# Softmax sums packed and spread by 0/1 matmuls in a four-stage graph network

### What does this kernel compute?

```python
# stage 2 (layer 0)
logits = jnp.einsum('bhqd,bhkd->bhqk', q, k) / np.sqrt(DK)
logits = logits + jnp.log(jnp.clip(adj, ADJ_MIN, None))[:, None, :, :]
attn = jax.nn.softmax(logits, axis=-1)
out = jnp.einsum('bhqk,bhkd->bhqd', attn, v)
out = out.transpose(0, 2, 1, 3).reshape(b, n, d)
out = out @ Wo.T + bo
return _layer_norm(x + out, gamma, beta)
...
# stage 3 (layer 1)
logits = logits + (2.0 * adj - 1.0)
weights = jax.nn.softmax(logits, axis=-1)
weights = weights * (0.25 + 0.75 * adj)
weights = weights / jnp.maximum(weights.sum(axis=-1, keepdims=True), 1e-06)
attended = jnp.einsum('bhnm,bhmd->bhnd', weights, v)
...
hidden = hidden + attended @ Wo + bo
h2 = _layernorm(hidden, g2, b2)
ff = jax.nn.gelu(h2 @ Wf1 + bf1, approximate=False) @ Wf2 + bf2
return hidden + ff
```

### What was edited?

The DMA now moves one sum row per half instead of 32 and folds its 512 values into four rows of 128 (`sums`), so that four heads lie in 16 rows per half and are inverted by one instruction. Matmuls with a matrix of zeros and ones (`sel`) spread the inverses over 32 rows per head in PSUM, and VectorE multiplies `o_t` by them. The last head's product has the same form as the others; its output is multiplied by the last 32 rows of the output weights apart, unnormalised, in units `z2`/`z3` whose extra column is the node's sum, and added to the residual scaled by that sum's reciprocal. The output product runs by halves of the nodes. `sums_t` is gone, and the split parts of heads 4 to 7 move to slots 2 and 3 of the ring, with a new wait on ScalarE. Part of the next graph's first products (`proj0`), the mask exponentials and the mask multiplications change place.

```diff
+SPREAD_AT = (H - 2, 6)
+Q = 4
...
-        parts = [region_p[:, 0:2 * N].bitcast(BF16).rearrange("p (s n) -> p s n", s=4),
-                 sums_t[:, :, :].rearrange("p c n -> p (c n)").bitcast(BF16).rearrange("p (s n) -> p s n", s=4)]
+        parts = [region_p[:, 2 * N * g:2 * N * (g + 1)].bitcast(BF16).rearrange("p (s n) -> p s n", s=4) for g in range(C)]
...
                         for c in range(2):
+                            row, at = 2 * DK * c + DK, 2 * DK * c + Q * (h % 4)
+                            sp.dma_start(sums[at:at + Q, g, :], o_raw[h % 2][row:row + 1, :]).then_inc(o_moved[h % 2], 16)
+                        for c in range(2):
                             cut = slice(c * HALF, (c + 1) * HALF)
-                            for dst, at in ((o_t, 2 * DK * c), (sums_t, 2 * DK * c + DK)):
-                                sp.dma_start(dst[r:r + DK, g, cut], o_raw[h % 2][at:at + DK, :])\
-                                  .then_inc(o_moved[h % 2], 16)
+                            sp.dma_start(o_t[r:r + DK, g, cut], o_raw[h % 2][2 * DK * c:2 * DK * c + DK, :])\
+                              .then_inc(o_moved[h % 2], 16)
...
+            def output_products(b, layer, n):
+
+                for half in range(2):
+                    pe.wait_ge(o_normal, b * 8 + layer * 4 + 3 + half)
+                    for i in (2 * half, 2 * half + 1):
+                        bank = free_bank("o" + n, i)
+                        for j in range(2):
+                            t = 2 * i + j
+                            nc.tensor.matmul(ps[:, bank, j * D:(j + 1) * D], y_tile(0, t), w["o" + n][:, 0, :],
+                                             start=True, stop=False)
+                            last = nc.tensor.matmul(ps[:, bank, j * D:(j + 1) * D], y_t[0:P - DK, 1, t * P:(t + 1) * P],
+                                                    w["o" + n][0:P - DK, 1, :], start=False, stop=True)
+                        last.then_inc(lin_done, 1)
+                    if half == 0:
+                        pe.wait_ge(o_out, att(b, layer, (0, H - 1), 1, 1))
+                    rows_in = slice(2 * DK * half, 2 * DK * (half + 1))
+                    for t in range(4 * half, 4 * half + 4):
+                        bank = free_bank("z" + n, t)
+                        nc.tensor.matmul(ps[:, bank, 0:D + 1], o_raw[1][rows_in, t % 4 * P:(t % 4 + 1) * P],
+                                         w_last[rows_in, layer, :], start=True, stop=True).then_inc(lin_done, 1)
+
+            def spread(b, layer, g):
+
+                pe.wait_ge(inverted, b * 4 + layer * 2 + g + 1)
+                for c in range(2):
+                    wait_bank(b, layer, ("spread", g, c))
+                for k in range(Q):
+                    for c in range(2):
+                        rows_in = slice(2 * DK * c, 2 * DK * c + 4 * Q)
+                        last = nc.tensor.matmul(ps[:, BANKS["spread", g, c], k * P:(k + 1) * P], sel[rows_in, k, :],
+                                                sums[rows_in, g, :], start=True, stop=True)
+                last.then_inc(spread_done, 1)
...
+                        if layer:
+                            next_values(b, range(4 + 2 * half, 6 + 2 * half))
...
                     heads(b, layer, "v" + n)
+                    output_products(b, layer, n)
                     if layer == 0:
-
-                        pe.wait_ge(max_done, att(b, 0, (0, H), T, 0))
                         next_keys(b)
-                    output_products(b, layer, "o" + n)
-                    if layer == 0:
-                        next_values(b)
+                        next_values(b, range(4))
...
+                    if (h, t) == (0, 2):
+
+                        for later_head in range(4, H):
+                            act.wait_ge(aug_loaded[later_head], b * AUG_COUNT + 16 * AUG_DMAS * (layer + 1))
                     for c in range(2):
                         act.wait_ge(st_done, att(b, layer, (0, h), 2 * T, 2 * t + c + 1))
...
+            def invert_sums(g):
+
+                return nc.vector.reciprocal(sums[:, g, :], sums[:, g, :])
+
+            def normalize_heads(b, layer, g):
+
+                dve.wait_ge(spread_done, b * 4 + layer * 2 + g + 1)
                 rows_in = slice(0, P if g == 0 else P - DK)
-                return nc.vector.reciprocal(sums_t[rows_in, g, cut], sums_t[rows_in, g, cut])
-
-            def last_head(b, layer):
...
+                    nc.vector.tensor_tensor(o_t[rows_in, g, cut], o_t[rows_in, g, cut], ps[rows_in, BANKS["spread", g, c], :],
+                                            ALU.mult).then_inc(o_normal, 1)
+
+            def add_products(b, layer, i):
+
+                n = "23"[layer]
+                if i % 2 == 0:
+                    for j in (i, i + 1):
+                        part = y[:, 2 * j:2 * j + 2, :]
+                        nc.vector.tensor_tensor(part, unit("o" + n, j).rearrange("p (t d) -> p t d", t=2),
+                                                part, ALU.add).then_inc(dve_emptied, 1)
+                wait_lin(dve, b, "z" + n, 2 * i + 1)
+                bank = bank_of("z" + n, 2 * i)
+                then(nc.vector.reciprocal(rden[:, 2 * i:2 * i + 2].rearrange("p (t a) -> p t a", a=1),
+                                          ps[:, bank:bank + 2, D:D + 1]))
+                wait_emptied(dve, b, "o" + n, i)
+                for t in (2 * i, 2 * i + 1):
+                    nc.vector.scalar_tensor_tensor(y[:, t, :], ps[:, bank + t % 2, 0:D], rden[:, t:t + 1],
+                                                   y[:, t, :], ALU.mult, ALU.add).then_inc(dve_emptied, 1)
+                wait_emptied(dve, b, "z" + n, 2 * i + 1)
...
-                    heads_moved(b, layer, 0)
-                    head(b, layer, H - 2, invert_quarter)
-
-                    nc.vector.tensor_tensor(o_t[:, 0, :], o_t[:, 0, :], sums_t[:, 0, :], ALU.mult)\
-                      .then_inc(o_normal, 1)
-                    def invert_half(t):
-                        if t == 5:
+                    def first_sums(t):
+
+                        if t == 3:
+                            heads_moved(b, layer, 0)
+                            invert_sums(0).then_inc(inverted, 1)
+                        if t == 6:
+                            normalize_heads(b, layer, 0)
+
+                    def second_sums(t):
+
+                        if t == 6:
                             heads_moved(b, layer, 1)
...
+                            invert_sums(1).then_inc(inverted, 1)
+                        if layer == 0 and t in EARLY_MASKS:
+                            make_mask3(b, EARLY_MASKS[t])
+
+                    head(b, layer, H - 2, first_sums)
+                    head(b, layer, H - 1, second_sums)
+                    normalize_heads(b, layer, 1)
```

More of the change, by code:

```diff
@@ L81, in bank_plan @@
                 order.append(("rows", h + 1))
+            if (h, t) == SPREAD_AT:
+                order += [("spread", 0, 0), ("spread", 0, 1)]
             order += [("scores", h, t, 0), ("scores", h, t, 1)]
+    order += [("spread", 1, 0), ("spread", 1, 1)]
     banks, previous, user, taken = {}, {}, {}, {SCORE_BANKS: 0, LATE_BANKS: 0}
@@ L138, in bank_of @@
         return LIN_BANKS + 2 + i % 2
+    if name in ("o2", "o3"):
+        return i
+    if name in ("z2", "z3"):
+        return LIN_BANKS + i % 4
     return PLACE[(name, i)] % LIN_BANKS + (LIN_BANKS if name in UPPER else 0)
-CONSTS = 7
+CONSTS = 10
 NORM_ORDER = [(0, 0, 0), (0, 1, 0), (0, 2, 0), (0, 0, 1), (0, 1, 1), (0, 3, 0), (0, 2, 1), (0, 3, 1),
@@ L211, in build @@
         o_raw = [sb(f"o_raw{i}", [P, HALF]) for i in range(2)]
+        sums = sb("sums", [P, C, P])
+        sel = sb("sel", [P, Q, P])
+        w_last = sb("w_last", [P, 2, D + 1])
         row_max_bf = [sb(f"row_max_bf{i}", [P, T], BF16) for i in range(2)]
@@ L445, in _ @@
             load(wq1_t, tiled("L1_WqT"))
-            for key, name in (("k1", "L1_WkT"), ("c1", "L1_gnn_Wc"),
+            load(wk1_t, tiled("L1_WkT"))
+            for key, name in (("c1", "L1_gnn_Wc"),
                               ("q2", "L2_WqT"), ("k2", "L2_WkT"), ("v2", "L2_WvT"),
@@ L449, in _ @@
                 load(w[key][:, :, :], tiled(name))
+            sp.wait_ge(last_zero, 1)
+            for i, name in enumerate(("L2_WoT", "L3_gnn_Wo")):
+                for c in range(2):
+                    load(w_last[2 * DK * c:2 * DK * c + DK, i, 0:D], a[name][D - DK:D, :])
             load(wf1[:, :, :], tiled("L3_gnn_Wf1"))
@@ L504, in graph @@
                         if h == H - 1:
+                            sp.wait_ge(o_out, att(b, layer, (0, h), 1, 1))
                             sp.sem_inc(o_moved[1], 64)
@@ L654, in wait_bank @@
                         pe.wait_ge(max_done, att(b, layer, (0, 0), T, FIRST_TILES))
+                elif before[0] == "spread":
+                    pe.wait_ge(o_normal, b * 8 + layer * 4 + 2 * before[1] + before[2] + 1)
                 elif before[0] == "rows":
```

(100 more changed lines are left out.)

56 lines of the change are left out of this document (23 added, 33 removed).

### What does the profiler show before the change?

One profiled execution on the slowest core, in us unless ns is written; L12 is line 12 of the kernel. 1 busy time (PEld: TensorE's weight loads), 2 busy tenths in 40 slices (PEclk: granted clock), 3 DMA queues, 4 the chain that ended last, 5 costly groups with the idle time before them and its releaser, 6 DMA issues. The chain is left out here.

```text
span 4405.9 us, 69070 instructions
## 1 busy us (share of the span) xinstructions
PE 4008.1 (91%) x21040; PEld 2132.4 (48%) x21040; DVE 3064.9 (70%) x5088; ACT 2175.0 (49%) x3830; POOL 1921.0 (44%) x1064
## 2 busy tenths in 40 slices
PE   7998999989999889998899898998989989899898
PEld 5534365343753437533375334743347433474334
DVE  3797737977379764797647976479755787557884
ACT  3365533655336553365534655246543466435563
POOL 1174702756026550365503655036540466404562
PEclk9999999999999999999999999999999999999999
DMA  3201102011020110201102011120111201111010
GB/s 108 75 20 34 51 16 73 18 35 51 25 66 16 37 49 30 61 16 37 48 30 62 14 39 49 32 58 13 39 49 37 54 13 40 51 37 51 10 42 15
DMA packets 106283, 176.52 MB, mean 40 GB/s; under 512 B 27296, under 2 KB 50336, under 8 KB 105888
## 3 DMA queue, kind: packets, MB, share of 16 engines
q1 hardware_dynamic: 105888, 171.69, 13.6%
HBM read 83.12 MB, written 8.39 MB: 21 GB/s over the span
## 5 line engine op out<-in xcount | busy, mean ns | idle before, releaser
L1485 POOL TENSOR_TENSOR region_p<-region_p,mask 128x1024 f32<-128x1024 f32 x608 | 1448.2, 2397 | 387.6 <-ACT region_p L947 385.4
L1226 DVE TENSOR_REDUCE row_max_bf<-ps 128x1 bf16<-128x1024 f32 x832 | 1012.2, 1221 | 143.0 <-PE ps L703 129.9
L734 PE MATMUL ps<-region_p,shelf 128*64 128x512 f32 x3584 | 926.8, 596 | 0.1
L947 ACT ACTIVATE region_p<-ps 128x512 f32<-128x512 f32 x1216 | 664.8, 595 | 437.8 <-PE ps L675 437.6
L675 PE MATMUL ps<-region_q,region_k 97*64 97x512 bf16 x4096 | 665.4, 386 | 45.1 <-DVE region_p L1212 44.6
L703 PE MATMUL ps<-region_k,region_q 96*64 96x512 bf16 x3712 | 580.0, 383 | 14.5 <-DVE row_max_bf L1222 14.5
L1212 DVE TENSOR_TENSOR region_p<-ps,mask 128x512 f32<-128x512 f32 x832 | 529.9, 680 | 36.3 <-ACT ps L943 35.8
L1495 POOL TENSOR_TENSOR rstd<-var_eps,minus_half 128x2 f32<-128x2 f32 (+1 forms) x160 | 116.6, 729 | 982.6 <-DVE var_eps L1157 982.6
L943 ACT ACTIVATE ps<-ps 128x512 f32<-128x512 f32 x832 | 446.1, 581 | 139.8 <-PE ps L675 133.2
L675 PEld LDWEIGHTS ps<-region_q,region_k 97*64 97x64 bf16 x4096 | 223.0, 109 | 455.4 <-DVE region_p L1212 206.0
L703 PEld LDWEIGHTS ps<-region_k,region_q 96*64 96x64 bf16 x3712 | 202.1, 110 | 451.5 <-issue 406.1
(11 more groups left out here) (160 smaller groups left out, 5255.9 us busy)
## 6 DMA issues: line engine op xcount, KB each, us to landing
mask<-in_adj SPq DMA_DIRECT2D x64, 512.0 KB, 7.4
mask<-in_adj_t SPq DMA_DIRECT2D x64, 512.0 KB, 3.5
y_t<-o_raw SPq DMA_DIRECT2D x224, 64.0 KB, 2.0
sums_t<-o_raw SPq DMA_DIRECT2D x224, 64.0 KB, 2.0
region_q<-region_p SPq DMA_DIRECT2D x192, 64.0 KB, 2.0
region_k<-region_p SPq DMA_DIRECT2D x192, 64.0 KB, 2.0
region_q<-sums_t SPq DMA_DIRECT2D x192, 64.0 KB, 2.0
region_k<-sums_t SPq DMA_DIRECT2D x192, 64.0 KB, 2.0
```

The source lines that it names most:

```text
L734: last = nc.tensor.matmul(ps[64 * c:64 * c + 64, VALUE_BANK, :], values_and_one, probs[:, t % RING, c * HALF:(c + 1) * HALF], start=(t == ...
L947: nc.scalar.activation(probs[:, t % RING, c * HALF:(c + 1) * HALF], scores_t, ACT.Exp, scale=DK ** -0.5).then_inc(exp_done, 1)
L1226: nc.vector.tensor_reduce(row_max_bf[i][:, t:t + 1], flat[:, pair_of(h[1], t) * HALF:(pair_of(h[1], t) + 2) * HALF], AX.X, ALU.max)\
L1485: nc.gpsimd.tensor_tensor(p, p, mask[:, t, :], ALU.mult).then_inc(masked_pool, 1)
```

### How long did it take before?

| | before |
|---|---|
| median of 3 runs | 4409.37 us |
| the profiled execution, span | 4405.9 us |
| PE busy | 4008.1 us, 91% |
| DVE busy | 3064.9 us, 70% |
| ACT busy | 2175.0 us, 49% |
| POOL busy | 1921.0 us, 44% |
| granted clock of TensorE | tenths 9 (90% or more) in all 40 slices |
| L1177, DVE inversions of `sums_t` | 96 of mean 2262 ns, 215.2 us busy |
| L1183, DVE inversion of the last head's sums | one per layer, 3.36 us in the two shown in the trace |

### What happened to the run time?

New time over old: 1.0516, so slower.

| | before | after |
|---|---|---|
| median, us | 4411.53 (4 runs, 4402.8 to 4414.69) | 4638.57 (4 runs, 4636.37 to 4639.86) |
| ratio to before | | 1.0516, 95% interval 1.0503 to 1.053 |
| the profiled execution, span | 4405.9 us | 4637.3 us |
| mean granted clock of TensorE | 0.970 | 0.949 |
| DVE busy | 3064.9 us | 2909.7 us |

The kernel became slower by 227 us, 5.2%, though VectorE has 155 us less to do.

The account below looks back on a forecast made before the run. VectorE and GpSimd were taken to set the pace where a layer ends, ScalarE's wait for copies to stop the engines where it starts. 4409 + 150 - 120 gave about 4435 us, expected between 4360 and 4485.

Parts of the forecast that it names:

- 150 us lost where heads begin: At each layer's start ScalarE waits for copies of heads 4 to 7: 9.3 us per layer, 150 us in all.
- 120 us won where layers end: In heads 6 and 7 and the tails: 8 us for one layer, 7 for the other, 120 us in all.
- a hole which stops the whole pipeline: Before head 0's tile 2 exponential: ScalarE's hole of 9.5 us also stops TensorE, with three score banks, and VectorE.
- The 4 us per layer in heads 6 and 7: In a layer's last two heads: about 4 us won, as GpSimd then works without gaps.
- The tails: From last mask to first output unit: 3 to 6 us won, 1 to 3 given back by reciprocal and scaled additions.
- The other way that the prediction named: Queues absorb 3 us of each hole, tails and last two heads win 10 us per layer: 4349 us; no chance given.
- VectorE's inversion time goes away: At the layer ends: the change takes about 15 us of inversion per layer from VectorE.

Follow-up runs that it names:

- five repaired forms: Kernel after with: wait narrowed, 4583.29 us; own memory for parts, 4475.68; both, 4423.42; both plus first spread later, 4368.75; then second spread moved too, 4348.25.

### Why was the prediction wrong?

The forecast was 4435 us, a small loss, as the balance of 150 us lost where heads begin and 120 us won where layers end (its own terms add to 4439). The kernel took 4638.57 us, above the upper bound of 4485 us. Of the 200 us between, about 10 belong to the loss where heads begin, 52 to 55 to a wait that the sum did not have, and 135 to the gain, which was a loss of 15.

**The main cause of the loss is the buffer change.** The split parts of heads 4 to 7 were put into two slots of the probability ring, so ScalarE must hold the exponential of head 0's third tile until SyncE has copied them all. Put into the kernel before by itself, this costs 160 us (4568.56 against 4408.83 us); taken out of the kernel after, it gives 163 us back (4475.68 against 4638.57 us). ScalarE's wait is seen 16 times, 137.7 us in all.

**That the buffer makes a hole which stops the whole pipeline was right, and nearly so its size.** The prediction took 9.3 us per layer, as a wait of 9.5 us, less 1.2 us caught up, and as much again for a slower clock; 10.0 us were measured. The wait itself is 8.6 us in the mean, and the rest lies behind it: TensorE stood 7.21 us, and its value products then ran at a granted clock of 0.50 (1.92 us for four records, 1.02 us six microseconds later).

Half of the next tile's scores were ready 6.6 us before ScalarE went on, and its exponential is done in place in PSUM and needs no slot of the ring; it still ran only behind the held one. The PSUM page of the Trainium skill ("PSUM — Partial Sum Buffer", section "Engine vs sequencer instructions") says that the queues of ScalarE, VectorE and GpSimd are strictly first in, first out, and that matmuls start and complete in program order. With that rule the trace agrees: of all exponentials behind the held one, none ran in the 8.44 us.

**The step that failed is the 120 us won at the layer ends.** With the parts in memory of their own and one wait of TensorE narrowed, the kernel takes 4423.42 us against 4408.83, so the rest of the change won nothing, and lost 15. The wait is the first point below, the two terms of the gain are the second and the third.

1. *A wait that the diff held and the sum did not: 52 to 55 us.* The order of the units that share the counters of emptied PSUM banks was changed, with the output units now ahead of `x_t`, the next graph's transposed input. TensorE's wait for "all units up to `x_t`" thereby came to include VectorE's last scaled addition, although the next graph's key product needs only ScalarE's copies. It stood 8.29 us per graph, and ScalarE, next in line, held back the normalised tiles that layer 1 starts from. Narrowed to ScalarE's count, 55 us came back in the kernel after (4583.29 us), and 52 us in the one with the parts in their own memory (4475.68 to 4423.42).

2. *The 4 us per layer in heads 6 and 7: a small loss instead.* From the sixth head's result to GpSimd's last mask, the kernel with both repairs takes 26.1 us in layer 0 and 23.7 in layer 1, where the kernel before took 25.5 and 22.4. The prediction supposed that GpSimd would work without gaps once VectorE's inversions were gone. Of its two gaps there, only the first shrank with them, from 2.52 to 1.08 us in layer 1. The second, 2.63 us, grew to 5.72 us: the matmuls that spread the inverses occupy TensorE 1.1 us, and their PSUM banks are needed for the next scores, which wait 1.52 us until VectorE has multiplied from them. With that spread two tiles later the gap was still 3.62 us. That move brought the time to 4368.75 us, 52 to 55 us less, 21 of them between the sixth and the seventh head's results; most of the rest went with TensorE's clock, which at the end of layer 0 was 0.50 before the move and 1.00 after it, in six of eight graphs.

3. *The tails: 1.5 us in layer 1, nothing in layer 0.* The forecast had 3 to 6 us, less 1 to 3 for the added instructions. In layer 1 the first unit of the kernel with both repairs is complete 3.6 us sooner after the last mask. But the feed-forward part starts later in the chain: both engines empty the transposed tiles only after the third unit's normalisation, each unit now carries a reciprocal and two scaled additions (0.17 and 0.88 us), and the third waits for two plain additions (1.28 us) where one of 0.69 us stood. The Gelu table is loaded 1.5 us sooner. In layer 0 the last unit is added 38.4 us after the seventh head's result in both kernels. There the last three value products ran at a granted clock of 0.50 and took 5.13 us, after TensorE had stood 1.60 us for one of GpSimd's masks and 1.03 us for an inversion that stood behind VectorE's mask update.

**The other way that the prediction named**, that the queues absorb a third of each hole, is refuted by the buffer change alone: each hole costs 10.0 us, more than its wait.

**That VectorE's inversion time goes away was right.** The inversions of the sums were 268.9 us (109.4 + 105.8 + 53.7); the 32 packed ones take 30.2 us. The multiplications by the inverses were 48 on VectorE (41.5 us) and 32 on GpSimd; now they are 64 on VectorE, of 0.68 us each. VectorE's busy time fell by 155 us in all. None of it reached the time, since the ends of the layers waited for the spread, the shared count and the longer additions. With the parts in their own memory, the wait narrowed and both spreads moved, the kernel took 4348.25 us against 4406.1, 58 us faster: half of the forecast gain was there to be had.

The 15 us by which the kernel with both repairs stays behind the kernel before lie in the stage from the Gelu load to the first head of layer 0. That stage takes 238.6 us there in each of the six middle graphs; in the kernel before it takes 238.8 us in two of them and 235.5 to 236.1 in the other four, with fewer stretches at a clock of 0.50. With the first spread moved it takes 236.0 to 236.6 us, though the stage has none of that code; why the clock fell was not tried. The moved first products, mask exponentials and mask multiplications of the change were not tried by themselves either, nor the packed sums apart from the last head's own product; what each of these costs or wins stays open.

### What carries over to other kernels?

Before giving two stages one buffer, read the last landing of the transfers out of it against the first write into it: the distance between the two rows is the price, once per use, where the engine that writes works in order. When units are reordered on a shared counter, go through every wait of the form "everything up to here" and ask what now stands inside it. A product that takes its result through PSUM banks which the next step needs holds that step until the bank is read: here the wait of 1.52 us fell to 0.23 us when the product was made two tiles later.

### What did the runs show of the hardware?

- An inversion on VectorE costs per column, not per value: 96 by 512 took 3325 ns, and 64 by 512, read from PSUM, 3358 ns. With 1730 ns for 128 by 256 that is 6.5 to 6.8 ns per column, while a multiplication of 128 by 1024 took 1225 ns, 1.2 ns per column. Folding four heads' sums into one row block of 128 columns made it 943 ns for four heads. The Trainium skill ("VectorE: DVE Perf Modes", section "First, the fixed hardware budget") says that the reciprocal is an iterated divide with a repeat count of 8; the trace agrees in direction, at 5.5 times the multiplication's time per column.
- What TensorE does at one place can set its speed at another: the same twelve records of value products took 5.13 us at a granted clock of 0.50 (the level of 1.2 GHz) and 2.79 us at 1.00 (2.4 GHz), and moving 1.1 us of work by two tiles changed one into the other in six of eight graphs. From the kernel after through its five repaired forms the time and the mean granted clock go together, from 4637.3 us at 0.949 to 4342.0 us at 0.985. The clock alone does not give the time: with the buffer change alone it was 0.949 too, at 4572.1 us.
